# New unit orders for all four compute engines of a fused Hyena, local-attention and mixture-of-experts kernel

**Profile.** One profiled execution on the slowest core, in us unless ns is written; L12 is line 12 of the kernel. 1 busy time (PEld: TensorE's weight loads), 2 busy tenths in 40 slices (PEclk: granted clock), 3 DMA queues, 4 the chain that ended last, 5 costly groups with the idle time before them and its releaser, 6 DMA issues.

```text
span 204.6 us, 4265 instructions; the slowest of 8 cores (198.2 to 204.6 us)
## 1 busy us (share of the span) xinstructions
PE 169.6 (83%) x1524; PEld 145.5 (71%) x1524; DVE 139.3 (68%) x456; ACT 110.3 (54%) x245; POOL 67.7 (33%) x66
## 2 busy tenths in 40 slices
PE   0689987889668899797877796787899798999995
PEld 0588886777446778576757575566788597799994
DVE  5503647699999786469995379994366765398553
ACT  2103640264787748982389972289741556363740
POOL 1102920279965546026584046830101201001000
PEclk9999999999996999999999999999699889999999
DMA  6999991031020000012000021000000000000000
GB/s 127 271 347 324 328 322 45 0 78 30 0 57 0 0 3 2 3 26 52 3 2 3 7 63 39 2 0 15 15 3 0 0 0 3 2 0 3 27 0 26
DMA packets 3814, 11.38 MB, mean 56 GB/s; under 512 B 465, under 2 KB 1746, under 8 KB 3410
## 3 DMA queue, kind: packets, MB, share of 16 engines
q1 hardware_dynamic: 3376, 10.79, 17.8%
q10 hardware_dynamic: 418, 0.33, 0.6%
HBM read 8.99 MB, written 0.26 MB: 45 GB/s over the span
## 4 chain that ended last, share of the span: by engine, by line
PE 37%; DVE 32%; ACT 17%; issue 7%; DMA 4%; SPq 0%; POOL 0%; DVEq 0%; ACTq 0%
PE ps L791 7%; ACT spectra L889 6%; DVE ps L987 5%; DVE t L987 5%; DVE ss L1129 5%; DMA pack_filters<-in_filters 4%; DVE peak L1147 3%; DVE pack_dft L987 3%; PE ps L565 3%; PE ps L497 3%; PE ps L494 3%; PE ps L495 2%; ACT L889 2%; ACT L925 2%; PE ps L517 2%
## 5 line engine op out<-in xcount | busy, mean ns | idle before, releaser
L1364 POOL TENSOR_TENSOR ss<-ss,neg_half 128x8 f32<-128x8 f32 x16 | 26.2, 1638 | 23.9 <-DVE ss L1133 23.5
L889 ACT ACTIVATE spectra<-ps,nm,ss 128x128 f32<-128x128 f32 x64 | 23.7, 464 | 5.0 <-DVE nm L987 5.0
L517 PE MATMUL ps<-still 128*128 128x256 f32 x136 | 21.7, 300 | 0.0
L1333 POOL TENSOR_TENSOR rs<-rs,neg_half 128x2 f32<-128x2 f32 x8 | 5.7, 718 | 45.7 <-DVE rs L987 45.6
L517 PEld LDWEIGHTS ps<-still 128*128 128x128 f32 x136 | 18.7, 198 | 0.6 <-issue 0.2
L964 ACT ACTIVATE pack_experts<-ps,pack_experts 128x256 f32<-128x256 f32 x32 | 12.7, 471 | 7.0 <-PE ps L497 7.0
L791 PE MATMUL ps<-pack_experts 128*128 128x128 f32 x128 | 15.8, 276 | 0.0
L791 PEld LDWEIGHTS ps<-pack_experts 128*128 128x128 f32 x128 | 15.1, 192 | 0.6 <-issue 0.5
L657 PE MATMUL ps<-pack_permute,spectra 128*128 128x128 f32 x64 | 10.8, 297 | 4.2 <-ACT spectra L889 4.1
L1129 DVE TENSOR_REDUCE ss<-sq 128x8 f32<-128x512 f32 x16 | 10.8, 678 | 3.3 <-ACT sq L853 3.3
L853 ACT ACTIVATE sq<-ps 128x512 f32<-128x512 f32 x16 | 9.6, 609 | 5.2 <-PE ps L490 2.7
(11 more groups left out here) (216 smaller groups left out, 486.7 us busy)
## 6 DMA issues: line engine op xcount, KB each, us to landing
pack_experts<-in_experts SPq DMA_DIRECT2D x1, 2120.0 KB, 25.9
vskew<-arena SPq DMA_DIRECT2D x14, 130.0 KB, 2.3
pack_attn<-in_attn SPq DMA_DIRECT2D x1, 1280.0 KB, 15.8
pack_ffn<-in_ffn SPq DMA_DIRECT2D x2, 601.0 KB, 18.2
pack_attn<-in_attn SPq DMA_DIRECT2D x1, 1152.0 KB, 18.9
pack_filters<-in_filters SPq DMA_DIRECT2D x1, 768.0 KB, 9.0
pack_dft<-in_dft SPq DMA_DIRECT2D x1, 704.0 KB, 10.3
pack_rope<-in_rope SPq DMA_DIRECT2D x1, 640.0 KB, 12.2
```

The source lines that it names most:

```text
L517: last = mm(o[:, 0:CP], still[:, 0:P], still[:, 0:CP], start=True, stop=True)
L889: last = activation(pr[g][:, par, j, :], o[:, j * FRAME:(j + 1) * FRAME], ACT.Exp, bias=nm[:, g, par, j:j + 1], scale=ss[:, ring("sim", (l ...
L1364: g_.tensor_tensor(ss[:, g4, 2, of_heads], ss[:, g4, 1, of_heads], neg_half[:, 0:HEADS], ALU.pow).then_inc(sem["rnorm"], 1)
```

**Starting point.**

- time, median of 3: 205.04 us (204.6 to 206.82)
- the profiled execution, its own time: 206.35 us
- its span (slowest core): 204.6 us, cores 198.2 to 204.6 us
- busy: PE, DVE, ACT, POOL: 169.6, 139.3, 110.3, 67.7 us
- chain that ended last, by engine: PE 37%, DVE 32%, ACT 17%, issue 7%, DMA 4%
- ScalarE table loads: 9 of 1.28 us each: L819 x1, L925 x4, L889 x3, L951 x1
- table loads that stand in the chain: 79.35, 82.29, 108.20, 111.71, 139.56, 142.55 and 168.62 us
- `pack_dft` (704 KB), issue to landing: 10.3 us
- first rows of the first projection (L490) in the chain: 39.48 us

**Task.**

```python
# x: (8, 512, 128)
x = x + hyena(layernorm(x))          # p = x @ proj_w + proj_b; v = p[0]; twice: v = irfft(rfft(v)*rfft(filter)) * p[stage+1]
x = x + ffn_block(layernorm(x))      # DEPTH = 2 layers
x = x + attn(layernorm(x))           # L1: Q,K,V; softmax over tril(QK^T)/sqrt(d); row sums times V
x = x + moe(layernorm(x))            # L1: 8 experts, top 2 by softmax gate, relu between W1 (128x256) and W2

def _layer(x, ...):                  # one layer of ffn_block
    h = shift_token(x)
    q, k, v = split(h @ wqkv)        # 8 heads of 64
    q = l2norm(q) * qs; k = l2norm(k) * ksc
    q, k = rotary_xpos(q, k)
    o = local_attention(q, k, v)     # windows of 64, each looks at itself and the one before
    x = x + o @ wo
    h = layernorm(shift_token(x)) * lg + lb
    a, g = split(h @ w1 + b1)
    return x + (a * gelu(g)) @ w2 + b2
```

**Modification.** The four strings of `PROGRAM` are replaced, with every unit kept. TensorE now begins with five `warm` units ahead of `hyT`; `hyV` comes ahead of the first `spec`; other fillers have other places (34 as before). In the first layer four `qkv` units of pair 0 come ahead of the second `xT` where there were two. GpSimd makes its rope tables (`rope0`) after seven `split` units instead of ahead of all. On ScalarE the third group of `w1` (Gelu) no longer has an `ex` behind it: all `ex` of layer 1 come ahead of it, and the next Exp is that of `sc`. The fourth group is followed by `gate` at once, where two `exA` stood between. PSUM banks are assigned anew.

```diff
--- before.py
+++ after.py
@@ -155,37 +155,37 @@
 
 PROGRAM = {
     "tensor": """
-        hyT.01 warm.2 warm.3 spec.4 hyV.56 warm.7 cvA.0 hyG.2 cvB.13 hyG.5 warm.6 spec.7 cvA.4 warm.0 cvB.16 warm.3
-        warm.7 warm.0 hyO.4 warm.1 warm.3 warm.7 warm.0 warm.6 warm.2 xT.5 warm.1 qkv.3 qkv.7 xT.4 qkv.0 qkv.6 qkv.2
-        qkv.1 warm.5 warm.0 qkt.3 warm.5 qkt.1 qkv.0 sim.53 qkv.7 qkv.4 qkv.1 qkt.6 qkt.2 pt.5 sim.62 pt.4 qkv.3
-        av.05 pt.4 qkt.6 qkt.7 pt.2 sim.06 av.74 ot.2 qkt.1 ot.5 wo.7 wo.0 qkt.4 sh.2 pt.1 sim.53 warm.7 fT.0 qkv.4
-        pt.6 w1.2 w1.7 w1.0 av.16 w2.2 warm.7 xT.0 pt.1 pt.5 qkv.6 ot.2 qkv.7 qkv.3 warm.1 qkv.0 qkv.4 warm.2 av.13
-        wo.5 ot.6 qkt.2 qkt.7 wo.1 sim.36 qkt.2 sh.7 qkt.0 sim.51 fT.2 pt.4 qkv.0 w1.7 w1.3 pt.2 w1.6 av.47 w2.2
-        pt.3 xT.6 pt.4 warm.5 qkv.1 qkv.2 warm.0 qkv.7 qkv.5 ot.3 warm.6 qkv.0 av.47 qkt.1 wo.6 ot.3 qkt.2 wo.4
-        sim.71 qkt.3 qkt.2 sh.5 sim.06 qkv.4 fT.3 warm.2 warm.7 pt.5 w1.1 w1.2 w1.7 pt.3 pt.0 w2.4 pt.1 av.27 av.65
-        zT.3 ot.4 l1p.01 ot.2 sc.76 wo.3 wo.4 sh.5 warm.0 warm.1 warm.2 warm.3 warm.4 fT.0 warm.6 w1.7 w1.1 zT.2
-        w1.3 gate.4 exA.5 exA.6 exA.0 w2.7 exA.2 gT.1 exB.3 gb.4 exA.5 zT.6 exA.7 l1p.10 sc.24 exB.6 exB.5 exA.3
-        exB.1 exB.6 exA.0 exB.5 exB.2 zT.4 exB.7 gate.3 exA.0 exA.1 exA.6 exA.4 exB.5 exB.2 gT.3 exA.0 gb.1 exB.6
-        exA.4 exA.7 exB.3 exB.0 exA.1 exB.5 exB.2 exB.6 warm.4
+        warm.0 warm.1 warm.2 warm.3 warm.4 hyT.56 warm.7 hyV.01 spec.2 cvA.3 hyG.4 cvB.57 hyG.6 warm.0 spec.1 cvA.2
+        cvB.35 warm.0 warm.7 hyO.1 warm.2 warm.3 warm.0 xT.7 warm.5 warm.4 qkv.6 qkv.2 qkv.3 xT.0 qkv.1 warm.5
+        warm.4 qkv.7 warm.3 qkv.5 qkt.4 qkt.6 sim.32 qkv.4 qkv.5 qkt.6 qkv.1 pt.0 qkv.3 qkt.6 qkv.7 sim.01 pt.6
+        qkv.2 warm.4 av.64 pt.0 pt.1 qkt.5 qkt.0 ot.6 av.41 sim.25 ot.6 qkt.0 wo.3 wo.4 qkt.1 sh.6 warm.0 pt.7
+        sim.34 fT.2 pt.0 w1.1 w1.7 w1.6 av.52 w2.0 pt.1 xT.7 warm.6 ot.5 warm.2 qkv.3 pt.0 qkv.6 av.27 qkv.4 ot.1
+        wo.0 wo.5 qkv.3 sh.2 qkt.7 qkt.4 qkv.1 warm.6 qkv.0 fT.5 warm.7 sim.46 w1.2 w1.0 qkt.7 w1.3 qkt.5 w2.7 xT.1
+        sim.20 qkv.5 qkv.3 qkv.7 pt.4 pt.1 pt.6 qkv.2 qkv.4 av.15 qkt.7 pt.0 qkt.3 ot.6 sim.15 av.73 wo.0 pt.6 ot.2
+        qkt.7 qkv.1 wo.3 pt.0 qkt.5 sh.6 sim.21 av.47 warm.3 pt.0 fT.5 ot.2 pt.6 warm.3 w1.4 w1.7 w1.1 av.35 w2.0
+        ot.6 wo.4 wo.7 warm.2 zT.1 sh.3 l1p.50 sc.64 warm.2 warm.7 warm.1 warm.5 fT.2 warm.7 warm.1 warm.3 w1.5 w1.0
+        zT.4 w1.6 gate.7 exA.1 exA.3 exA.2 w2.5 exA.4 gT.0 exB.6 gb.7 exA.1 zT.5 exB.3 l1p.02 sc.47 exA.6 exB.5
+        warm.3 exA.0 exA.2 exB.1 exB.6 exB.3 exB.5 zT.4 exB.7 gate.0 exA.2 exA.1 exA.4 exA.6 exB.0 exB.2 exA.1 gT.4
+        exA.3 gb.5 exB.6 exA.7 exB.4 exA.1 exB.5 exB.3 exB.0 exB.2
     """,
     "scalar": """
-        hyT sd spec split cvB split split split split masks split spec split split split cvB split xT sq xT sq vc sq
-        vc qkt qkt sq sq ex qkt qkt vc ex sq pt pt sq ex ex qkt qkt split pt pt sq split ex ot qkt ot qkt split ex
-        fT pt pt w1 w1 w1 ex ex xT pt vc sq ot sq vc pt sq sq ot qkt qkt qkt qkt ex fT ex pt w1 pt w1 split w1 ex ex
-        vc xT pt sq sq split pt vc sq ot sq qkt ot qkt qkt qkt ex ex fT ex w1 vc w1 w1 ex pt pt pt pt zT ot l1p ot
-        sc fT w1 zT w1 w1 exA exA gate gT exA exA zT exA l1p sc exA exA exA zT exA exA gate exA exA gT exA exA exA
+        hyT sd spec cvB split masks split split split spec split split split split cvB split xT split sq sq vc split
+        sq qkt vc qkt split xT sq sq ex sq qkt pt vc qkt ex sq pt ex ex split pt sq pt vc qkt ot qkt ot qkt ex qkt
+        pt ex fT w1 pt w1 w1 ex xT ex sq pt pt split split ot sq vc ot qkt qkt sq sq vc fT w1 w1 qkt w1 qkt ex xT ex
+        sq ex pt sq pt vc sq ex pt sq qkt qkt pt ot ex ex pt ot vc qkt pt qkt ex ex fT pt pt w1 w1 w1 ot ot zT l1p
+        sc fT w1 zT w1 w1 gate exA exA gT exA exA zT l1p exA exA sc exA exA zT exA gate exA exA exA gT exA exA exA
         exA
     """,
     "vector": """
-        lnA lnA lnB lnB bf sd cvB cvC cvI cvB cvC xadd lnA xadd lnB lnA xT lnB rope rope xT rope mx rope mx rope mx
-        mx rope nrm rope mx nrm nrm nrm rope wo wo mx sh fl mx fT mx w1 w1 w1 nrm nrm w2 xT rope rope nrm nrm rope
-        wo wo rope sh mx fl mx mx fT mx w1 w1 w1 nrm w2 nrm xT rope rope nrm nrm rope rope wo wo mx sh mx fl mx mx
-        fT add2 w1 w1 w1 w2 lnA nrm lnB nrm nrm zT nrm l1p sc wo wo sh av1 fl lnA add2 fT lnB w1 zT w1 w1 gate w2
-        lnA lnB gb zT exB sc exB l1p exB av1 lnA exB lnB exB zT exB exB gate exB gb exB exB exB exB exB exB exB exB
+        lnA lnA lnB lnB bf sd cvB cvC cvI cvB cvC xadd lnA xadd lnB lnA xT lnB rope rope rope xT mx rope mx rope mx
+        mx rope nrm nrm rope nrm nrm rope mx wo wo sh mx fl mx fT mx w1 w1 w1 nrm nrm w2 xT rope nrm nrm rope wo wo
+        sh fl rope fT rope w1 w1 w1 mx mx w2 xT mx mx rope rope nrm nrm rope mx mx nrm nrm wo rope wo sh mx mx fl
+        nrm nrm fT add2 w1 w1 w1 nrm nrm w2 lnA wo lnB wo zT sh sc fl l1p av1 lnA fT add2 lnB w1 zT w1 w1 gate w2
+        lnA lnB gb exB zT exB l1p sc exB av1 lnA lnB exB zT exB gate exB exB exB gb exB exB exB exB exB exB exB exB
     """,
     "gpsimd": """
-        lnA lnA rope0 split split split split split lnA lnA rn kr split split rn rn kr rn split split split rn kr rn
-        split rn kr rn sh fl rn rn kr rn kr sh rn fl split split split split rn kr rn rn kr rn sh fl lnA sh fl lnA
+        lnA lnA split split split split split split split rope0 lnA lnA split rn kr rn rn kr rn rn kr rn split split
+        rn kr rn sh fl split split rn kr rn sh fl rn kr rn rn kr split split split rn rn kr rn sh fl lnA sh fl lnA
         lnA lnA
     """,
 }
```

**Forecast.** Limits: filter pack, then TensorE at the start; VectorE in the first attention layer; TensorE at the end. 205.0 - 3.5 (start) - 1.3 (table load) = 200.2 us, interleaving plus or minus 3 us; range 195.5 to 205.5 us.

**Effect.** Run time went down by 5.9%.

The change took the kernel from 204.82 to 193.16 us (medians of four runs each, 192.3 to 194.1 us after): a ratio of 0.941, 95% interval 0.934 to 0.949. The profiled execution took 192.89 us with a span of 191.1 us. I had forecast 200.2 us, with 195.5 us as the lower end.

A forecast was written before the change was run, and what follows sets the result against it.

The forecast's parts named there:

- the start as the sure gain, 3 to 4 us: Start: fillers and the values' projection ahead of the first spectrum; up to 4.4 us less, 3 to 4 us kept.
- the forward transform begin at 12.6 us instead of 16.99 us: Start: forward transform begins at 12.6 us if its table is there by then; up to 4.4 us.
- The spectrum itself, for which I had put 2.0 us: Start: five fillers bring TensorE to full rate, so the first spectrum's 16 matmuls take 2.0 us less.
- the VectorE-bound attention hands the lead on: First attention layer, limited by VectorE: it passes on the start's gain of 3 to 4 us.
- the table loads, 1.3 us: ScalarE: nine loads stay; the second of the pair near 140 us moves to the global softmax, giving about 1.3 us.
- the interleaving, put at plus or minus 3 us around zero: Rest of the reordering: could not be summed, as busy work is unchanged; plus or minus 3 us allowed.
- busy work is unchanged: Rest of the reordering: engines' busy work stays the same; plus or minus 3 us allowed.
- The slower way that I named: VectorE-bound stretch waits once per pair, some 2 us each: about 208 us; chance of any slower result 0.13.
- the clock could fall back before the filters land: Start: clock falls back in the pause before the filters; 2 us less gain, about 202 us; no chance given.

The follow-up runs named there:

- the second half: Kernel before with the new orders from the first w2 of layer 0 to the end, old ones up to there: 198.0 us, ratio 0.973.

**Why the direction was right and the size wrong.**

**The outcome and its main cause.** The kernel went from 204.8 to 193.2 us because VectorE, and with it the chain, waits less from the first attention layer on, most of all behind ScalarE's table loads. From layer 1's first transposes to the gate, core 0 took 84.1 us before and 77.4 us after, with VectorE idle for 23.7 and 18.7 us. Of those 6.7 us, 3.8 us are table loads that no longer hold anything up: with Relu in place of Gelu, which takes all table changes away, the stretch took 78.8 us in the old orders and 75.9 us in the new ones, so that the loads cost 5.3 us before and 1.5 us after. The other 2.9 us are the order itself, and 1.8 us of them are VectorE's instructions taking less time each. A further 2.0 us came from the first attention layer with its feed-forward part up to the first w2 (41.2 to 39.2 us) and 1.6 us from the start; 0.5 us were lost between the two stretches. That makes 9.8 us on core 0, which kept the full clock in these stretches. The rest of the 11.7 us lies in the slower cores: before, the granted clock fell in one or both of these stretches on four of the eight cores, which then took 0.9 to 2.1 us longer each time; after, it did so on none. With the new orders only from the first w2 on, the kernel took 198.0 us (ratio 0.973); with the new orders only up to it, 200.6 us (0.976); with both, 193.2 us (0.941).

**Step mis-sized: the start as the sure gain, 3 to 4 us.** It brought 1.6 us on core 0 and 2.2 us on core 7. I had the forward transform begin at 12.6 us instead of 16.99 us, because the first spectrum's 16 matmuls took 3.78 us at a lower rate. Those were the figures of core 7, the slowest. On the other seven cores of the same execution the 16 matmuls took 2.0 to 3.4 us and the forward transform (L577) began between 13.4 and 15.1 us. Core 0 before:

```profile
9.68 2.10 PE L565 MATMUL ps<-pack_filters 128*128 128x128 f32 x16 [0.19 <-DMA pack_filters<-in_filters]
...
13.89 1.13 PE L577 MATMUL ps<-arena,pack_dft 128*128 128x128 f32 x8
```

Core 0 after:

```profile
10.14 1.95 PE L565 MATMUL ps<-pack_filters 128*128 128x128 f32 x16
11.92 1.06 PE L577 MATMUL ps<-arena,pack_dft 128*128 128x128 f32 x8
```

Seven cores now begin the forward transform between 11.6 and 12.3 us, so 12.6 us was about right as the new time; the old time was not 16.99 us but 13.9 us as the median over cores, which leaves about 2 us. The spectrum itself, for which I had put 2.0 us, went from 2.10 to 1.95 us on core 0.

On core 7 it was the new time that failed, too. The projection that was put into the wait for the filters has a wait of its own: its weights, sent from ScalarE's queue at 1.28 us beside the large packs, land only at 9.65 us on core 7. Behind that pause the granted clock fell to its lower level of 1.2 GHz. Stretches of core 7 after, in one-microsecond steps (the clock is the third number from the end):

```profile
8.00:9.00 1.00, 0.02 (x1) 0.00 (x0) 0.96 (x4) 0.37 (x1) 0.00 (x0) 1.00 0.99 326
9.00:10.00 1.00, 0.00 (x0) 0.00 (x0) 0.20 (x1) 0.00 (x0) 0.00 (x0) 1.00 0.99 281
10.00:11.00 1.00, 0.90 (x4) 0.81 (x5) 0.00 (x0) 0.00 (x0) 0.00 (x0) 0.76 0.98 330
11.00:12.00 1.00, 1.00 (x7) 1.00 (x6) 0.00 (x0) 0.27 (x1) 0.00 (x0) 0.50 1.07 355
12.00:13.00 1.00, 1.00 (x7) 1.00 (x7) 0.42 (x1) 0.10 (x1) 0.00 (x0) 0.50 1.07 333
```

TensorE was busy for 0.02 us in the 2 us from 8 to 10 us, then the clock read 0.76 and 0.50. The last transpose ahead of the pause had taken 0.27 us, against 0.42 us before.

Last, the lead did not show in the time when it stood alone. With the new start and the old order of the attention layer the kernel took 203.5 us, ratio 0.999 (0.994 to 1.005); with the new order up to the first w2 added it took 200.6 us. I had written that the VectorE-bound attention hands the lead on. In the new kernel it does: the stretch from the row sums to the first w2 took 39.2 us on all eight cores, whether it began at 35.7 or at 38.5 us. With the new start ahead of the old attention order the granted clock fell inside that stretch on every core, and it took 41.9 us or more, where cores of the old kernel at full clock took 41.2 us. Why the clock falls there is open.

**Step with the right mechanism and a wrong size: the table loads, 1.3 us.** I counted the one load that moves. Eight of the nine loads are table changes. Together they cost 203.9 - 197.5 = 6.4 us in the old orders (ratio 0.967, 0.961 to 0.973), and 193.2 - 189.5 = 3.7 us in the new ones (a single run); on core 0 alone they cost 198.5 - 192.8 = 5.7 us and 188.7 - 186.5 = 2.2 us. So some 3 us were to be had from the same nine loads. In the large stretch stand six of them in either order, 7.7 us of ScalarE's time, and they cost 5.3 us in the one and 1.5 us in the other: the price depends on what stands behind a load and who waits for it. The timeline of ScalarE before, core 0 (start us, us):

```profile
134.10 1.51 ACT L889 ACTIVATE spectra<-ps,nm,ss 128x128 f32<-128x128 f32 x4
135.62 1.28 ACT L925 ACT_TABLE_LOAD   x1
136.92 0.47 ACT L925 ACTIVATE pack_ffn<-ps,pack_ffn 128x256 f32<-128x256 f32 x1
137.29 0.58 ACT L861 COPY arena<-ps 128x512 f32<-128x512 f32 x1
137.76 0.84 ACT L925 ACTIVATE pack_ffn<-ps,pack_ffn 128x256 f32<-128x256 f32 x2
138.62 1.28 ACT L889 ACT_TABLE_LOAD   x1
139.91 1.51 ACT L889 ACTIVATE spectra<-ps,nm,ss 128x128 f32<-128x128 f32 x4
```

Four exponentials and a load stand ahead of the first Gelu, for which VectorE waits 2.5 us, and a load and four more exponentials stand ahead of the transposes of pair 1. After, on core 0:

```profile
125.80 2.90 ACT L889 ACTIVATE spectra<-ps,nm,ss 128x128 f32<-128x128 f32 x8 [2.34 <-DVE nm L987]
128.55 0.60 ACT L915 ACTIVATE hn_hi<-ps,pack_ffn 128x256 fp32r<-128x256 f32 x1
129.00 0.58 ACT L915 ACTIVATE ps<-ps,pack_ffn 128x256 f32<-128x256 f32 x1
129.45 1.13 ACT L899 COPY pT<-ps 128x512 f32<-128x512 f32 x2
130.60 1.28 ACT L925 ACT_TABLE_LOAD   x1
131.89 0.84 ACT L925 ACTIVATE pack_ffn<-ps,pack_ffn 128x256 f32<-128x256 f32 x2
```

All eight exponentials and the copies of their transposes are done first, and no Exp load follows before the global softmax. The Trainium skill, "ScalarE: Activation LUTs", section "Table sets: the hidden batching unit", says to put all functions of one set together and then those of the other. The new order does this within layer 1, though the count of loads stays at nine: what changed is what stands behind them. The Trainium skill, "ScalarE: Activation LUTs", section "What ACT_TABLE_LOAD costs", gives 1283 ns for the load, which the trace shows, and another 1.38 us of drain for every switch, which the trace doesn't show: the Gelu starts at 136.92 us, 0.02 us after the load's end. By that figure of the Trainium skill eight switches are estimated at 21.3 us; taking them away gained 6.4 us.

The loads also touch the clock. Around the pair of loads on core 7 before (TensorE's busy time is the second number):

```profile
142.00:144.00 2.00, 0.86 (x7) 0.86 (x8) 0.87 (x2) 1.97 (x4) 0.00 (x0) 1.00 0.32 73
144.00:146.00 2.00, 1.34 (x10) 1.15 (x9) 1.08 (x6) 2.00 (x6) 0.00 (x0) 0.74 0.01 2
146.00:148.00 2.00, 2.00 (x31) 1.67 (x31) 0.56 (x5) 1.29 (x3) 0.71 (x1) 0.50 0.00 0
```

TensorE had work for 0.86 of 2 us there, and in the next 4 us the granted clock read 0.74 and 0.50. On the three cores on which it fell there, the large stretch took 86.2 us instead of 84.1 us; without loads it took 78.7 to 78.8 us on all eight. Without loads the cores of the old orders mostly kept the full clock: 24 of 32 readings of a core's mean clock were 0.997 or more, against 25 of 88 with loads. The time counts the slowest of eight cores, so a part of the 6.4 us is likely this; core 0, at full clock with and without loads, gained 5.7 us.

**Step that failed most: the interleaving, put at plus or minus 3 us around zero.** Besides the start and the loads, the new orders brought 2.0 + 2.9 - 0.5 = 4.4 us on core 0, and the slower cores, whose clock no longer falls in these stretches, some 2 us more. I took "busy work is unchanged" as a reason for no sum, although the change acts on waits, and the trace before had them. From 100 to 120 us on core 7 VectorE (third) was busy for 12.66 of 20 us and ScalarE (fourth) for 16.30 us, and the chain there ran through exponentials, both loads and Gelu:

```profile
100.00:120.00 20.00, 15.75 (x152) 12.65 (x151) 12.66 (x38) 16.30 (x35) 6.87 (x7) 1.00 0.06 15
```

The product behind Gelu waited for 7.4 us in eight waits on core 0; it waits for 3.1 us now. Nor was busy work unchanged: VectorE's fell by 1.7 us in the large stretch and by 1.0 us in the one before it (37.3 to 36.3 us).

**The rivals.** The slower way that I named, one more wait per pair from the exponentials ahead of Gelu and the late rope tables, did not come about: the stretch in question became shorter. That the clock could fall back before the filters land did happen on core 7, but for a wait that I had not seen, that of the projection weights.

**What stays open.** Which part of the second half brings its 6 us. The new orders from layer 1's pair 0 on, behind the old ones, took 205.8 us (1.014, 1.004 to 1.024), with a wait of VectorE of 7.4 us where the two orders meet; with the last tile's scores moved ahead the ratio was 1.008 (0.991 to 1.025) and 5.0 us of that wait were left. The new orders up to the same unit and the old ones behind took 198.75 us in a single run, with a wait of TensorE of 3.2 us where they meet. From layer 1's first transposes to the gate the first kind took 87.2 us or more and the second 81.9 to 84.2 us, while the second half as a whole took 78.5 to 78.6 us, against 84.1 us before. Each part depends on what the other delivers, and no run here separates them.

**What to carry to other kernels.**

When a change only reorders, add up the waits of the engine that bounds each stage and what ends them; that is most of what there is to win, and an unchanged list of instructions says nothing against it. Price a table load by the work that queues behind it on ScalarE and by the engines that wait for that work, not by its own duration. Read a start on all cores before it is priced: the slowest core's figures were not those of the others. Test a mixed order from both ends, and read the waits at the place where the two orders meet before its total.

**What the runs showed that I had not expected.**

The fillers ahead of the first transposes did raise TensorE's rate, but behind a pause of 2 us the next three microseconds were granted at 0.76, 0.50 and 0.50. The granted clock in the rows is also not the whole story of the rate at the start: before, the stretch from 11 to 15 us reads 1.00 on core 7, yet the 16 matmuls took 3.78 us there against 1.78 us later. And the new start without the new attention order had none of 48 readings of a core's mean clock at 0.997 or more, while the new orders from the first w2 on had 26 of 32.

Some small instructions of VectorE took longer beside GpSimd's. The clamp of the sums of squares, 128x8 elements, took 0.16 us in most cases, but 1.10 us once on core 0 before, where GpSimd subtracted a piece of weights:

```profile
116.38 1.29 POOL L1328 TENSOR_TENSOR e_w_lo<-pack_experts,e_w_hi 128x512 fp32r<-128x512 f32 x1 [7.69 <-ACT e_w_hi L816]
116.60 1.10 DVE L1133 TENSOR_SCALAR ss<-ss 128x8 f32<-128x8 f32 x1
```

All 16 of these on core 0, before and after (total us, mean ns):

```profile
L1133 DVE TENSOR_SCALAR ss<-ss 128x8 f32<-128x8 f32 x16 | 4.2, 264 | 0.0
```

```profile
L1133 DVE TENSOR_SCALAR ss<-ss 128x8 f32<-128x8 f32 x16 | 2.9, 180 | 0.0
```

The 16 small subtractions for the maxima (`nm`) went from 5.6 to 3.8 us in the same way. From the row sums of layer 0 on, each of these two kinds that took over 0.3 us on core 0 before ran beside a GpSimd instruction. The new orders place GpSimd's work elsewhere, and the two kinds went from 4.8 to 2.7 us in the large stretch, which accounts for VectorE's shorter busy time there; no run here changes GpSimd's order alone.
